# Moving the second layer norm's statistics and apply within a pipelined transformer block on one core

## The diff under test

On VectorE the statistics of a group's first half now follow its addition directly, ahead of step 2's add_sine, and the statistics of the second half follow the second addition at the end of step 2. The normalisation moves from the start of step 4, behind `hT_low`, to the end of step 3 (all one step later in the last windows). On GpSimd `add_exp_q` moves from step 4 to step 2, and the last residual addition from the start of step 3 to step 4. On TensorE the transposes of the first layer norm come ahead of step 3's `ffn_down`, and the bias product that opens each of the two output banks waits for its own half of `gate_out` alone.

```diff
--- before.py
+++ after.py
@@ -448,8 +448,6 @@
                 late = int(not do_a)
                 for f in range(FC):
                     c = C + f
-                    if f == 3 and not first:
-                        residual(G - 1, *((b, 0) if g else (b - 1, 1)))
                     if f == 3 + late and do_b:
                         rstd_b(J)
                     if f == 1 and do_kv:
@@ -458,14 +456,16 @@
                         add_bias(c - 1, g, f - 1)
                     elif not first:
                         add_bias(c - 1, 1 - g, FC - 1)
+                    if f == 2 and do_kv:
+                        add_exp_q(H - 1, b + LEAD - 1 if g == 0 else b + LEAD, 1 - g)
+                    if f == 4 and not first:
+                        residual(G - 1, *((b, 0) if g else (b - 1, 1)))
                     if f == 7 and do_b and do_next(b, g):
                         q_scale(J + 1, b + 1, g)
                     if f == 6 and more_a:
                         rstd_a(H + 1)
                     if f == 5 and do_b and do_next(b, g):
                         q_times_ksum(J + 1, b + 1, g)
-                    if f == 4 and do_kv:
-                        add_exp_q(H - 1, b + LEAD - 1 if g == 0 else b + LEAD, 1 - g)
 
             windows(gp, window)
             add_bias(GROUPS * FC - 1, 1, FC - 1)
@@ -974,11 +974,10 @@
                         positive_part(H - 1, 3, b + LEAD - 1 if g == 0 else b + LEAD, 1 - g)
                     if f == 2 + late and do_b:
                         add_x(J, 0, bj, gj)
+                        stats_b(J, 0, bj, gj)
                     if f == 4 and do_a:
                         hT_low(H, 0, g)
                         hT_low(H, 1, g)
-                    if f == 4 + late and do_b:
-                        apply_b(J, bj, gj)
                     if f == 0 and g == 1 and not is_last(b):
                         gate_m(b + 1)
                     if not (first and f == 0):
@@ -993,15 +992,14 @@
                     if f == 0 and do_a:
                         scale_a(bh, g)
                     if f == 3 + late and do_b:
-                        stats_b(J, 1, bj, gj)
+                        apply_b(J, bj, gj)
                     if f == 6 and do_a:
                         positive_part(H, 1, bh, g)
                     if f == 6 and more_a:
                         stats_a(H + 1, bn, gn)
                     if f == 2 + late and do_b:
                         add_x(J, 1, bj, gj)
-                    if f == 2 + late and do_b:
-                        stats_b(J, 0, bj, gj)
+                        stats_b(J, 1, bj, gj)
                     if f == 5 and do_a:
                         positive_part(H, 0, bh, g)
                     if f == 7 and do_b and do_next(b, g):
@@ -1151,12 +1149,11 @@
                 if isinstance(c, int) and c == 0:
                     pe.wait_ge(w2_lo_s, 1)
                     pe.wait_ge(b2_s, 2)
-                if f == 0:
-                    if not (isinstance(G, int) and G == 0):
-                        pe.wait_ge(z_s, 2 * G)
-                    for p in range(2):
-                        pe.matmul(Y[p][:, :], ones2[:, :], b2_rows[:, :], start=True, stop=False)
                 for t in range(TPG):
+                    if f == 0 and t % 2 == 0:
+                        if not (isinstance(G, int) and G == 0):
+                            pe.wait_ge(z_s, 2 * G - 1 + t // 2)
+                        pe.matmul(Y[t // 2][:, :], ones2[:, :], b2_rows[:, :], start=True, stop=False)
                     sl = slice(t * P, (t + 1) * P)
                     last = passes(Y[t // 2][:, (t % 2) * D:(t % 2 + 1) * D],
                                   (a_hi[:, f % 2, sl], a_lo[:, f % 2, sl]),
@@ -1267,6 +1264,9 @@
                         project(H, 1, bh)
                     if f == 7 and g == 0 and not is_last(b):
                         m_products(b + 1)
+                    if f == 3 and do_a:
+                        pe.wait_ge(x1_s, 2 * J + 1)
+                        transpose_a(H)
                     if not (first and f < 3):
                         ffn_down(c - 3, G - (f < 3), (f - 3) % FC)
                     if f == late and do_b:
@@ -1281,9 +1281,6 @@
                         qk_bank_free(H, 0)
                         pe.wait_ge(v_s, 2 * H + 1)
                         project(H, 2, bh)
-                    if f == 3 and do_a:
-                        pe.wait_ge(x1_s, 2 * J + 1)
-                        transpose_a(H)
                     if f == 2 and do_kv:
                         if g == 1:
                             pe.wait_ge(mg_s, b + 2)
```

## The computation

```python
h = _layernorm(x) * (1 + ca) + sa
q, k = elu(h @ Wq + bq) + 1, elu(h @ Wk + bk) + 1     # 16 heads of 16
v = h @ Wv + bv
kv = einsum('bhnd,bhne->bhde', k, v)
att = einsum('bhnd,bhde->bhne', q, kv) / (einsum('bhnd,bhd->bhn', q, k.sum(2)) + EPS)
x = x + ga * (att @ Wo + bo)
h = _layernorm(x) * (1 + cb) + sb                     # the second layer norm
hid = h @ W1 + b1                                     # 256 -> 1024
q = hid + (cos(theta) * w_re + sin(theta) * w_im) * (w_im * sin(theta + 0.1 * hid)) * 0.1
x = x + gb * (relu(q) @ W2 + b2)                      # 1024 -> 256
```

## The kernel as it stood

| | before |
|---|---|
| time, median of 3 runs (lowest to highest) | 782.41 us (781.18 to 782.59) |
| the profiled execution: its own time / span in the trace | 780.0 us / 778.2 us |
| granted TensorE clock over the span | 0.98 |
| TensorE matmul busy | 709.8 us (91%), 4267 instructions |
| VectorE busy | 600.5 us (77%), 1232 |
| ScalarE busy | 432.6 us (56%), 682 |
| GpSimd busy | 354.7 us (46%), 455 |
| chain that ended last | PE 51%, DVE 24%, issue 10%, ACT 8%, POOL 4% |

### Its profile

The page is one execution under the profiler, slowest core; times in us unless marked ns, Lnnn a source line. Parts: engine busy times, 40 slices in busy tenths (PEclk is TensorE's granted clock), DMA queues, the critical chain, the costliest instruction groups (busy, mean ns, idle before and its releaser), DMA issues.

```text
span 778.2 us, 12866 instructions
## 1 busy us (share of the span) xinstructions
PE 709.8 (91%) x4267; PEld 622.1 (80%) x4267; DVE 600.5 (77%) x1232; ACT 432.6 (56%) x682; POOL 354.7 (46%) x455
## 2 busy tenths in 40 slices
PE   6998848999989999999989999999989999899895
PEld 4576737898878888888879888888879888788785
DVE  3864867878797888878797887879698876968774
ACT  1423437485756566475756656575745756456463
POOL 3043424445454635456354654546444544645342
PEclk9979989999999999999999999999999999999998
DMA  5350000010020002000020001000000000000000
GB/s 192 114 184 0 14 0 1 1 41 2 6 84 15 28 0 88 0 13 27 0 88 13 27 0 53 34 13 27 1 35 15 28 1 35 0 29 1 35 28 27
DMA packets 9913, 25.33 MB, mean 33 GB/s; under 512 B 1026, under 2 KB 6222, under 8 KB 8852
## 3 DMA queue, kind: packets, MB, share of 16 engines
q1 hardware_dynamic: 9740, 24.81, 8.9%
q10 hardware_dynamic: 136, 0.05, 0.0%
HBM read 16.38 MB, written 8.48 MB: 32 GB/s over the span
## 4 chain that ended last, share of the span: by engine, by line
PE 51%; DVE 24%; issue 10%; ACT 8%; POOL 4%; DMA 1%; DVEq 1%; POOLq 0%; SPq 0%; ACTq 0%
PE U L1030 5%; PE U L1032 5%; PE U L1031 5%; PE Y L1030 4%; PE Q L1030 4%; PE Y L1031 4%; PE Y L1032 4%; PE Q L1031 3%; PE Q L1032 3%; DVE wk L866 3%; DVE xn_b L852 3%; DVE a_lo L878 3%; ACT er L512 3%; DVE st_b L841 2%; ACT L512 2%
## 5 line engine op out<-in xcount | busy, mean ns | idle before, releaser
L1030 PE MATMUL Y<-w_hi,a_hi 128*128 128x256 f32 x512 | 149.6, 292 | 2.4 <-DVE a_lo L878 2.4
L1031 PE MATMUL Y<-w_lo,a_hi 128*128 128x256 f32 x512 | 144.7, 283 | 0.0
L1032 PE MATMUL Y<-w_hi,a_lo 128*128 128x256 f32 x512 | 144.6, 282 | 0.0
L552 ACT ACTIVATE nt<-U,cur_f 128x512 int32<-128x512 f32 x128 | 88.0, 687 | 97.8 <-PE U L1032 96.1
L878 DVE SCALAR_TENSOR_TENSOR a_lo<-wk,a_hi 128x512 fp32r<-128x512 f32 x128 | 108.7, 849 | 29.3 <-ACT a_hi L566 29.3
L417 POOL TENSOR_SCALAR wk<-wk,cur_f 128x512 f32<-128x512 f32 x128 | 91.0, 712 | 87.4 <-DVE wk L872 87.3
L872 DVE SCALAR_TENSOR_TENSOR wk<-wk,gcoef,U 128x512 f32<-128x512 f32 x128 | 94.1, 735 | 40.9 <-ACT wk L558 40.8
L1030 PE MATMUL U<-h_hi,w_hi 128*128 128x512 f32 x256 | 109.6, 428 | 3.4 <-DVE h_lo L858 1.9
L866 DVE SCALAR_TENSOR_TENSOR wk<-U,nt 128x512 f32<-128x512 f32 x128 | 87.9, 687 | 26.6 <-ACT nt L552 25.0
L1030 PEld LDWEIGHTS Y<-w_hi,a_hi 128*128 128x128 f32 x512 | 97.1, 190 | 7.5 <-DVE a_lo L878 3.4
L1032 PE MATMUL U<-h_hi,w_lo 128*128 128x512 f32 x256 | 102.0, 398 | 0.0
(11 more groups left out here) (188 smaller groups left out, 1530.6 us busy)
## 6 DMA issues: line engine op xcount, KB each, us to landing
xr<-in_L_attn_x SPq DMA_DIRECT2D x8, 1024.0 KB, 4.8
out<-xr SPq DMA_DIRECT2D x16, 512.0 KB, 2.6
stage<-in_L_ffn_W SPq DMA_DIRECT2D x2, 1024.0 KB, 5.5
q_ring<-in_L_wmod SPq DMA_DIRECT2D x1, 1536.0 KB, 6.6
ga_b<-full_rows SPq DMA_DIRECT2D x8, 128.0 KB, 2.7
bv_b<-full_rows SPq DMA_DIRECT2D x8, 128.0 KB, 3.0
gb_b<-full_rows SPq DMA_DIRECT2D x8, 128.0 KB, 2.9
stage<-in_L_attn_Wq SPq DMA_DIRECT2D x1, 256.0 KB, 9.2
```

The lines of the kernel that those rows point to most:

```text
L552: act.activation(turns_i[:, f % 2, :], U[f % 2][:, :], ACT.Identity, scale=0.1 / TURN, bias=cur_f[:, g, f:f + 1]).then_inc(kr_s, 1)
L1030: pe.matmul(out, a[0], b[0], start=first, stop=False)
L1031: pe.matmul(out, a[0], b[1], start=False, stop=False)
L1032: return pe.matmul(out, a[1], b[0], start=False, stop=last)
```

## On the chip

Faster: a run takes 2.7% less time than it did.

The changed kernel takes 758.96 us (median of 4 runs, 756.47 to 761.09); the kernel before takes 782.41 us. The ratio is 0.973, 95% interval [0.9703, 0.9756]: 2.7% faster. The profiled execution of after took 761.09 us, span 759.3 us, 18.9 us less than the traced span of before. The medians are 23.45 us apart, because the traced execution of before (780.0 us) was faster than its median and that of after slower.

A forecast was written before the change was run, and what follows sets the result against it. TensorE, 91% busy, was taken to bound the kernel. Seven windows at 1.4 us and eight at 1.2 us sum to 19.4 us gained; some 2.5 us taken off gave 765.5 us as likeliest, range 760.5 to 774.

The forecast's parts named there:

- TensorE is the limit: Whole kernel: TensorE 91% busy; its largest wait, 22.0 us in 15 times, is for the second layer norm's normalised rows.
- Filled gap: VectorE ahead of step 2's add_sine: first-half statistics fill 1.11 us idle; 7 windows gain 1.4 us, 8 gain 1.2 us.
- The forecast of the timeline: Window read: second statistics end near 390.9, deviation ready near 392.4, normalisation 392.7 to 394.4, hT_low ends near 395.7.
- The same gain in the last three windows: Pipeline's end: its windows were counted among the 15 gaining 1.4 or 1.2 us each, with no separate term.
- 2.5 us taken off: Deduction of some 2.5 us for GpSimd's additions running beside VectorE's statistics and for waits appearing elsewhere.
- GpSimd's additions could hold up the deviation: GpSimd's add_exp_q (2.97 us), ahead of the deviation, starts late: 1.4 us more 15 times, about 803 us; chance of slower 0.08.
- The normalisation's move ahead of hT_low: VectorE, end of step 3: hT_low goes behind the normalisation; both are there when TensorE arrives, 1.4 us of wait goes.
- TensorE's transposes moved at no cost: TensorE: the moved transposes are the same work and cost nothing.

## Review

### Why the prediction was right, and where it was off

The main cause, shown: VectorE takes the second layer norm's statistics earlier, those of the first half ahead of step 2's add_sine and those of the second half at the end of step 2. With these two moves and TensorE's new order alone, and everything else as before, the kernel took 758.37 us, as fast as the whole change (758.96 us); TensorE's order by itself brought nothing that can be told. TensorE's wait at the transposes of the second layer norm fell from 22.0 us to 2.7 us, 19.3 us in traces whose spans differ by 18.9 us.

The first half's statistics went into time in which VectorE had stood still (1.11 us a window). That move alone, made to the kernel before, took it from 781.08 to 771.95 us; the changed kernel without it took 773.04 and not 758.96 us. Alone it took the waits of the first twelve windows from 15.7 to 4.8 us (the whole change: to 1.8 us) and left those of the last three at 6.3 us. With the second half's statistics and TensorE's order beside it, they were 2.7 and 0.4 us.

- **TensorE is the limit, and its wait for the normalised rows is what can be won.** Right. It does the same 711 us of matmuls before and after.
- **Filled gap, 1.2 to 1.4 us a window.** Right in size in the steady windows for the change as a whole: 88.6 us a pair became 86.0, 1.3 us a window. The filled gap by itself gave 0.6 us a window (87.5 us a pair), since a part of the wait came back at the bias product, and undoing it in the changed kernel cost 1.15 us a window (88.3 us a pair); the rest needs the second statistics' move beside it. That TensorE's new order adds nothing to it is shown only in the finished change. The forecast of the timeline held too: with the start of the first addition as the common origin, the normalisation was forecast for 8.8 us behind it and came 9.0 us behind it.
- **The same gain in the last three windows.** Wrong for these windows, where no first layer norm stands beside. The forecast gave them 1.2 to 1.4 us each, like the others. Their waits were 2.3, 2.0 and 2.0 us and fell to 0, 0.5 and 0.5. Moving the first statistics alone left them as they were. In the kernel before, the second statistics come right ahead of the normalisation in the last two, and VectorE stood 1.43 us for GpSimd's deviation, with no hT_low to cover it. (In the first of the three the reading of the key-value sum covers that, and the normalisation took 3.67 us beside add_exp_q.) What takes the waits away is the second half's statistics a step earlier: the end stretch fell from 158.6 us to between 150.4 and 153.9 us in every kernel that had them there, whatever else was undone. The sum came out right (19.4 us forecast, 19.3 us measured) partly by luck: the first twelve windows gave 13.9 us, less than the 15 to 16 us forecast for them, and the last three 5.3 us, more than about 4.
- **2.5 us taken off for new waits and for GpSimd beside VectorE.** This is the step that failed. The forecast ended at 765.5 us with a low end of 760.5, and 758.96 lies 1.5 us below it. Both things happen, but neither adds to the sum. New waits came to 1.7 us (1.2 for add_sine, 0.5 for the key-value sum), and others fell: TensorE's idle time over the whole span went from 68.4 to 48.5 us, 19.9 us less, against the 19.3 us at the transposes. GpSimd lengthens the normalisation in the first twelve windows (about 1.76 us beside add_bias, 1.38 us beside an idle GpSimd), but it did so by as much before. Only in the last three does it cost anew: there the residual addition makes it 2.6 to 3.0 us, and the end stretch 1.3 us longer than with GpSimd's order of before; this is already inside the 19.3 us. Without the term the sum gives 763.0 us. The remaining 4 us are the difference between the medians (23.45 us) and between the traces (18.9 us): the profiled execution of before was 2.4 us faster than its median, and that of after, the slowest of its four, 2.1 us slower. The four spread from 756.5 to 761.1 us with a mean granted clock of 0.982 to 0.976. That part was not forecast.
- **GpSimd's additions could hold up the deviation.** The mechanism was right, the place wrong. add_exp_q was forecast to end just in time and did; it, now ahead of the deviation, holds nothing up: GpSimd was free 0.76 us before the statistics arrived. The residual addition would have, had it been left where it was. With GpSimd's order of before the changed kernel took 773.28 us, because VectorE stood 1.19 us a window for a deviation that GpSimd began only behind the residual. The forecast didn't ask what would happen without the reordering.
- **The normalisation's move ahead of hT_low.** The forecast gave it no loss, since TensorE waits for both it and hT_low. Which of the two comes first is neutral, but the move isn't: put back behind hT_low, the kernel took 753.05 us, ratio to before 0.964 [0.960, 0.969] against 0.973 [0.970, 0.976]. At its new place it runs beside add_bias (1.75 us long instead of 1.38), and it needs the deviation 1.3 us sooner. So the change is faster in spite of this part. With it, GpSimd's new order is worth 14.3 us (773.28 us without it); with the normalisation behind hT_low it is worth 5.3 us (758.37 against 753.05 us).
- **TensorE's transposes moved at no cost.** Right: with TensorE's old order the kernel took 760.72 us, which is no difference that can be told.

How much of the 5.9 us between the medians of the changed kernel and of the one with the normalisation behind hT_low is due to the normalisation's length stays open. Of the 8.1 us between their traced spans, 4.6 us lie behind the first window's transposes of the second layer norm (0.65 us for a steady pair of windows) and 3.4 us ahead of them, where the granted clock differs too (0.69 and 0.83 from 90 to 120 us).

### What to carry to other kernels

Between two waits of the limiting engine, add up the helper engine's work and its idle time. Work that can be moved into an idle stretch gains up to its full length (here 1.15 us a window beside the other moves, 0.6 us alone, since another wait took its place), while swapping two pieces that the limiting engine both needs gains nothing by itself and can cost, if one of them then runs beside a third engine. Before work is moved earlier, ask what it takes from a third engine and what stands ahead of that there; a piece of other work left between request and use (here hT_low, 1.3 us) can cover that engine's latency. With it in place the missing reordering of GpSimd's list cost 5.3 us and not 14.3; both together were fastest (753.05 us). Look at the windows of the pipeline's end apart, since they have other gaps.

### What the runs showed of the hardware

VectorE's normalising instruction (128x256 float32, SBUF to SBUF) took 0.40 us with GpSimd idle and 0.79 us when it started 0.28 us after GpSimd's add_bias, ending 0.14 us behind it. Beside GpSimd's residual addition (four of 128x256, from two SBUF tiles) the four instructions took 2.64 us and the additions 3.37 us, against 1.38 us and, in the kernel before, 2.83 us. A VectorE instruction with one operand in PSUM (hT_lo) took 0.7 us with add_bias beside it and without.

The granted TensorE clock from 90 to 120 us, ahead of the first window's transposes of the second layer norm, was 0.89 in the trace of before and 0.69 in that of after, which is between the two levels of 1.2 and 2.4 GHz, so both occurred in the stretch; those transposes came at 134.04 us and not at 132.10 us. Of the other kernels one had 0.89, one 0.83 and four 0.69 to 0.71. No run here shows what decides it.
